# Graph attention in four layers: one-hot blocks compared on VectorE instead of kept in memory, and wider transfers for segment marks and results

## The edit

Layers 0 and 2 compare a ramp of 1 to 128, kept in PSUM, with each edge's node number on VectorE, and so make the one-hot blocks in place; layer 1 does the same with one instruction for each block that also multiplies by the weight. Layer 3 stages the blocks from `ST` as layer 0 did before, on TensorE and ScalarE, through another bank of PSUM. The stores and loads of one-hot blocks are gone. The segment marks lie in memory by group, so that one transfer loads a group's marks, and the results of a group leave in one transfer. (Bookkeeping for the dense fallback is left out below.)

```diff
-        self.S_io = [sem(f"S_io{n}") for n in range(4)]
+        self.ruler = sem("ruler")
...
-        self.seg_d = dr("segments", [T, FW], BF16)
+        self.seg_d = dr("segments", [T // 2, 4, HW], BF16)
...
-        self.S_d = dr("onehot", [T, P, EC])
...
+    def ramp(self):
+
+        return self.bank(1, 128, P)
...
-        self.sp_dma(e, self.seg_d, self.segb, self.seg_in)
-        e.wait_ge(self.seg_in, 16)
+        for half in range(2):
+            self.sp_dma(e, self.seg_d[:, 2 * half:2 * half + 2, :], self.segb[:, 512 * half:512 * half + HW], self.seg_in)
+        e.wait_ge(self.seg_in, 32)
...
-        for half in range(2):
-            self.sp_dma(e, self.d0[half * 2 * H:(half + 1) * 2 * H, b, :],
-                        wide(self.seg_d[2 * n:2 * n + 2, 512 * half:512 * half + HW], 1, H), self.d0_in[b])
+        self.sp_dma(e, self.d0[0:4 * H, b, :], wide(self.seg_d[n], 1, H), self.d0_in[b])
...
-    def sp_S_store(self, e, U):
-        here, there = self.S_part(U)
-        e.wait_ge(self.S_ok, U + 1)
-        self.sp_dma(e, there, here, self.S_io[U % 4])
-
-    def sp_S_load(self, e, U):
-        here, there = self.S_part(U)
-        e.wait_ge(self.S_io[U % 4], 16 * (U // 4))
-        e.wait_ge(self.agg, U - 3)
-        self.sp_dma(e, here, there, self.S_io[U % 4])
-
-    def sp_out(self, e, t):
-        e.wait_ge(self.x_new, 64 + t + 1)
-        self.sp_dma(e, self.io["out"][P * t:P * t + P, :], self.xs[:, t, :], self.out)
+    def sp_out(self, e, n):
+        e.wait_ge(self.x_new, 64 + 2 * n + 2)
+        self.sp_dma(e, self.io["out"].rearrange("(t p) d -> p t d", p=P)[:, 2 * n:2 * n + 2, :],
+                    self.xs[:, 2 * n:2 * n + 2, :], self.out)
...
-            if L.n:
-                for U in range(96 * L.n, 96 * L.n + 4):
-                    self.sp_S_load(e, U)
...
-            for U in range(96 * L.n + 6 * n, 96 * L.n + 6 * n + 6):
-                if L.n == 0:
-                    self.sp_S_store(e, U)
-                elif U + 4 < 96 * (L.n + 1):
-                    self.sp_S_load(e, U + 4)
...
-    def act_stage(self, e, L, t):
-
-        for U in range(3 * (T * L.n + t), 3 * (T * L.n + t) + 3):
-            z, (many, k) = U % 4, self.many(U)
-            if L.n == 0:
-                e.wait_ge(self.staged, U + 1)
-                if U >= 4:
-                    e.wait_ge(self.agg, U - 3)
-                    e.wait_ge(self.S_io[z], 16 * (U // 4))
-                e.activation(self.S_part(U)[0], self.bank(1, 0, P * many), ACT.Copy).then_inc(self.S_ok)
-            else:
-                e.wait_ge(self.S_io[z], 16 * (U // 4 + 1))
-                e.wait_ge(self.p_ok, 2 * (16 + t // 2 + 1))
-                for i in range(many):
-                    o = (k + i) * 2 + t % 2
-                    m = e.activation(self.S[:, z, i, :], self.S[:, z, i, :], ACT.Copy,
-                                     scale=self.pw[:, t // 2 % 2, o:o + 1])
-                m.then_inc(self.S_ok)
+    def act_stage(self, e, t):
+
+        for U in range(3 * (3 * T + t), 3 * (3 * T + t) + 3):
+            many, _ = self.many(U)
+            e.wait_ge(self.staged, U - 9 * T + 1)
+            e.wait_ge(self.agg, U - 3)
+            e.activation(self.S[:, U % 4, 0:many, :].rearrange("p i n -> p (i n)"), self.bank(7, 0, P * many),
+                         ACT.Copy).then_inc(self.S_ok)
...
+            if n >= 2:
+                e.wait_ge(self.S_ok, 3 * T + 6 * (n - 1))
...
+                self.act_stage(e, 2 * n)
+                self.act_stage(e, 2 * n + 1)
...
+        e.tensor_copy(self.ramp(), self.iotaE[:, 1:P + 1]).then_inc(self.ruler)
...
+    def vec_onehot(self, e, L, U):
+
+        t, z, (many, k0) = U // 3 % T, U % 4, self.many(U)
+        e.wait_ge(self.ruler, 1)
+        if U >= 4:
+            e.wait_ge(self.agg, U - 3)
+        if L.n != 1:
+            e.tensor_tensor(self.S[:, z, 0:many, :], wide(self.ramp(), 1, many), wide(self.irel[:, t, k0:k0 + many], 2, P),
+                            ALU.is_equal).then_inc(self.S_ok)
+            return
+        e.wait_ge(self.p_ok, 2 * (16 + t // 2 + 1))
+        for i in range(many):
+            o = (k0 + i) * 2 + t % 2
+            m = e.tensor_scalar(self.S[:, z, i, :], self.ramp(), self.irel[:, t, k0 + i:k0 + i + 1],
+                                self.pw[:, t // 2 % 2, o:o + 1], ALU.is_equal, ALU.mult)
+        m.then_inc(self.S_ok)
...
+            if L.n < 3:
+                self.vec_onehot(e, L, 3 * (T * L.n + t) + u)
             e.tensor_tensor(vv[:, k0:k1], vv[:, k0:k1], wide(p[:, k0:k1, :], 3, L.hd), ALU.mult).then_inc(self.weighed)
...
-            if L.n != 1:
+            if L.n == 1:
+                for U in range(3 * (T + 2 * n), 3 * (T + 2 * n) + 6):
+                    self.vec_onehot(e, L, U)
+            else:
                 self.vec_weigh(e, L, 2 * n)
                 self.vec_weigh(e, L, 2 * n + 1)
...
-        if U:
-            e.wait_ge(self.S_ok, U)
+        e.wait_ge(self.S_ok, U)
         for i in range(many):
             a = P * (k + i)
-            m = e.matmul(self.bank(1, P * i, P), self.ST[:, t, a:a + P], self.identb[:], start=True, stop=True)
+            m = e.matmul(self.bank(7, P * i, P), self.ST[:, t, a:a + P], self.identb[:], start=True, stop=True)
         m.then_inc(self.staged)
...
-        if L.n < 2:
-            e.wait_ge(self.S_ok, U + 1)
-        else:
-            e.wait_ge(self.S_io[z], 16 * (U // 4 + 1))
+        e.wait_ge(self.S_ok, U + 1)
...
 
         for i in range(3):
-            if L.n == 0 and i == 0:
-                self.pe_stage(e, L, U)
-            if L.n == 0 and i < 2:
+            self.pe_add(e, L, U + i)
+
+    def pe_last_group(self, e, L, n, U):
+
+        x = 5 * (2 * n + 3)
+        self.pe_stage(e, L, U)
+        for i in range(6):
+            if i < 5:
                 self.pe_stage(e, L, U + i + 1)
-            self.pe_add(e, L, U + i)
-
-    def pe_last_group(self, e, L, n, U):
-
-        x = 5 * (2 * n + 3)
-        for i in range(6):
             self.pe_add(e, L, U + i)
```

More of the change, by code:

```diff
@@ L541, in __init__ @@
                 self.eq = u[:, 2 * EC + T * 26:2 * EC + T * 26 + 960].rearrange("p (c s) -> p c s", c=40)
-                self.irt, self.seg = u[0:T, 0:EC], u[0:T, EC:EC + FW]
-                self.segb = u[0:T, EC + FW:EC + FW + FW // 2].bitcast(BF16)
+                self.segb, self.seg = u[0:T, 0:FW // 2].bitcast(BF16), u[0:T, EC:EC + FW]
+                self.irt = u[0:T, 2 * EC + T * 26 + 40 * 24 + 16 - EC:]
         with ExitStack() as own:
@@ L713, in sp_layer @@
                 if n:
-                    self.sp_out(e, 2 * n - 2)
-                    self.sp_out(e, 2 * n - 1)
+                    self.sp_out(e, n - 1)
         if hi == 16:
@@ L720, in sp_layer @@
             if L.n == 3:
-                self.sp_out(e, 30)
-                self.sp_out(e, 31)
-                e.wait_ge(self.out, 16 * T)
+                self.sp_out(e, 15)
+                e.wait_ge(self.out, 16 * 16)
     def gp_look(self, e):
@@ L1001, in act_layer @@
                 continue
-            if L.n < 2:
-                self.act_stage(e, L, 2 * n)
             if L.n == 0:
@@ L1009, in act_layer @@
                     self.act_q1(e, n - 2)
-            if L.n < 2:
-                self.act_stage(e, L, 2 * n + 1)
             if 0 < n < 15:
@@ L1331, in vec_edges @@
         e.wait_ge(self.irt_ok, 1)
+        e.tensor_copy(self.ramp(), self.iotaE[:, 1:P + 1]).then_inc(self.ruler)
+        e.wait_ge(self.irt_ok, 1)
         e.wait_ge(self.v, vs.n)
@@ L1392, in vec_shift @@
         e.wait_ge(self.turned_raw, G + 1)
-        e.wait_ge(self.d0_in[b], 32 * (G // 2 + 1))
+        e.wait_ge(self.d0_in[b], 16 * (G // 2 + 1))
         if G:
@@ L1762, in pe_tile @@
         for i in range(3):
-            if L.n == 0 and i == 0:
-                self.pe_stage(e, L, U)
-            if L.n == 0 and i < 2:
-                self.pe_stage(e, L, U + i + 1)
             self.pe_add(e, L, U + i)
@@ L1771, in pe_last_group @@
         x = 5 * (2 * n + 3)
+        self.pe_stage(e, L, U)
         for i in range(6):
+            if i < 5:
+                self.pe_stage(e, L, U + i + 1)
             self.pe_add(e, L, U + i)
@@ L1817, in _ @@
                     s.sp_layer(e, L3, 0, 16)
[L1818 to L1823, removed]
         @block.gpsimd
@@ L1839, in _ @@
                     e.nop().then_inc(halt)
-                    e.wait_ge(halt, 5)
+                    e.wait_ge(halt, 4)
                     general.gpsimd(e)
```

## What the kernel has to compute

```python
h = jnp.maximum(_layernorm(x, axis=-1), 0.0)
x = x + _L0_gnn_ref(h, adj, L0_gnn_W, L0_gnn_a)
...
e = s_i[:, None, :] + s_j[None, :, :]
e = jax.nn.leaky_relu(e, negative_slope=0.2)
e = jnp.where((adj == 0)[:, :, None], -jnp.inf, e)
alpha = jax.nn.softmax(e, axis=1)
out = jnp.einsum('ijh,jhd->ihd', alpha, Wh).reshape(n, heads * d)
...
scores = jnp.einsum('hnd,hmd->hnm', q, k) / np.sqrt(HEAD_DIM)
scores = scores + mask[None, :, :]
attn = jax.nn.softmax(scores, axis=-1)
ctx = jnp.einsum('hnm,hmd->hnd', attn, v)
```

## The kernel as it stood

| | us |
|---|---|
| median of three runs | 2159.39 (2157.97 to 2161.56) |
| the profiled execution, its own time | 2164.32 |
| its span in the profile | 2162.5 |
| TensorE matmuls, busy | 1403.8 (65%) |
| VectorE, busy | 1349.8 (62%) |
| GpSimd, busy | 1284.6 (59%) |
| ScalarE, busy | 669.5 (31%) |

### One profiled run, no edit

One profiled execution on the slowest core, in us unless ns is written; L12 is line 12 of the kernel. 1 busy time (PEld: TensorE's weight loads), 2 busy tenths in 40 slices (PEclk: granted clock), 3 DMA queues, 4 the chain that ended last, 5 costly groups with the idle time before them and its releaser, 6 DMA issues.

```text
span 2162.5 us, 25032 instructions
## 1 busy us (share of the span) xinstructions
PE 1403.8 (65%) x8310; PEld 1026.5 (47%) x8310; DVE 1349.8 (62%) x2895; ACT 669.5 (31%) x1358; POOL 1284.6 (59%) x1299
## 2 busy tenths in 40 slices
PE   3656224677777625767777437877778477777776
PEld 2434223555555414555555334555555255555555
DVE  3768897777878522333333245655556289999997
ACT  6777350433333313444444202222222100000000
POOL 0000077777777067777775277777773477777771
PEclk9555556888888757887888568989989788888898
DMA  9997035565656145565555246666664578888883
GB/s 375 405 372 260 14 95 141 164 178 167 175 168 171 53 122 150 164 168 163 162 162 158 74 130 178 188 186 191 193 187 143 180 250 280 274 272 268 268 269 111
DMA packets 206533, 412.48 MB, mean 191 GB/s; under 512 B 37594, under 2 KB 85536, under 8 KB 206400
## 3 DMA queue, kind: packets, MB, share of 16 engines
q0 software_dynamic: 71680, 213.24, 35.6%
q1 hardware_dynamic: 117056, 176.46, 23.7%
q10 hardware_dynamic: 17664, 21.12, 2.8%
HBM read 357.85 MB, written 52.86 MB: 190 GB/s over the span
## 4 chain that ended last, share of the span: by engine, by line
POOL 34%; PE 23%; DVE 17%; issue 15%; ACT 7%; DMA 2%; SPq 1%; ACTq 0%; POOLq 0%; DVEq 0%
POOL s_gb L773 34%; PE ps L1705 11%; PE ps L1617 5%; DVE s_gb L1441 3%; ACT s_a L805 2%; PE ps L1655 2%; DVE s_F L1398 2%; DVE s_F L1396 2%; DVE s_ST L1286 2%; PE ps L1683 1%; PE ps L1666 1%; DVE s_sc L1384 1%; DMA s_adj<-in_adj_dram 1%; ACT s_tb L876 1%; PE ps L1599 1%
## 5 line engine op out<-in xcount | busy, mean ns | idle before, releaser
L773 POOL DMA_INDIRECT s_gb<-s_tab,s_ji x1280 | 1280.4, 1000 | 585.3 <-issue 384.5
L1705 PE MATMUL ps<-s_gb,s_S 128*128 128x260 f32 (+1 forms) x2560 | 716.6, 440 | 58.6 <-issue 30.3
L1705 PEld LDWEIGHTS ps<-s_gb,s_S 128*128 128x128 f32 x2560 | 556.5, 224 | 163.1 <-DVE s_gb L1441 33.0
L1441 DVE TENSOR_TENSOR s_gb<-s_gb,ps 128x1024 f32<-128x1024 f32 (+1 forms) x288 | 278.4, 1034 | 10.5 <-ACT ps L978 10.5
L1617 PE MATMUL ps<-s_wx,s_hT 128*128 128x264 f32 (+2 forms) x512 | 220.2, 565 | 77.2 <-ACT s_tb L911 35.9
L1354 DVE TENSOR_TENSOR s_sc<-s_sc,s_gb 128x80 f32<-128x80 f32 (+1 forms) x48 | 10.8, 226 | 349.9 <-DMA s_gb<-s_tab,s_ji 347.5
L1666 PE MATMUL ps<-s_ident,s_sc 128*16 128x128 f32 (+1 forms) x384 | 71.9, 341 | 233.6 <-DVE s_sc L1359 233.4
L1655 PE MATMUL ps<-s_qs,s_ST 128*128 128x256 bf16 x960 | 156.7, 328 | 47.5 <-DVE s_tmp L1380 33.4
L1617 PEld LDWEIGHTS ps<-s_wx,s_hT 128*128 128x128 f32 x512 | 108.9, 235 | 139.7 <-ACT s_tb L913 44.6
L1666 PEld LDWEIGHTS ps<-s_ident,s_sc 128*16 128x16 f32 (+1 forms) x384 | 36.8, 103 | 255.8 <-DVE s_sc L1359 241.8
L1655 PEld LDWEIGHTS ps<-s_qs,s_ST 128*128 128x128 fp8e4 x960 | 108.9, 117 | 92.1 <-DVE s_tmp L1380 43.0
(11 more groups left out here) (188 smaller groups left out, 1647.5 us busy)
## 6 DMA issues: line engine op xcount, KB each, us to landing
s_adj<-in_adj_dram SPq DMA_DIRECT2D x32, 2048.0 KB, 14.9
s_S<-s_onehot SPq DMA_DIRECT2D x192, 256.0 KB
s_gb<-s_tab,s_ji POOLq DMA_INDIRECT x1280, 3.6
s_onehot<-s_S SPq DMA_DIRECT2D x64, 256.0 KB
s_S<-s_onehot SPq DMA_DIRECT2D x96, 128.0 KB
s_tab<-s_tb ACTq DMA_DIRECT2D x32, 260.0 KB, 3.7
s_tab<-s_tb ACTq DMA_DIRECT2D x32, 256.0 KB, 4.4
s_q<-s_qs SPq DMA_DIRECT2D x16, 384.0 KB, 3.2
```

Of the source, the lines that this page charges most:

```text
L773: e.indirect_dma_start(gb[:, 0, k, :], None, self.tab_d[L.n], bass.IndirectOffsetOnAxis(ap=self.idx[:, t, k:k + 1], axis=0)).then_inc(self ...
L1441: e.tensor_tensor(vv[:, k0:k1], vv[:, k0:k1], wide(p[:, k0:k1, :], 3, L.hd), ALU.mult).then_inc(self.weighed)
L1705: m = e.matmul(o, self.S[:, z, i, :], g4[:, 0, k, lo:lo + o.shape[1]], start=(k == 0), stop=(k == KT - 1))
```

## A guess before measuring

The prediction took the gathers on GpSimd to set most of the order, about 26 us a pair of tiles. It summed 2159.4 + 4 (layer 0) + 1 (layers 1 and 2) + 10 + 1 (layer 3) = 2175 us, range 2138 to 2205.

## On the chip

The edit cost 1.1% of the run time.

The changed kernel takes 2185.96 us (median of six runs, 2182.82 to 2188.7) against 2160.47 us of the kernel before on the same chip: a ratio of 1.0113, with a 95% interval of 1.0099 to 1.0128. It is slower by about 1.1%. The profiled execution took 2184.1 us, with a span of 2182.3.

A forecast was written before the change was run, and what follows sets the result against it.

The forecast's parts named there:

- Slower, 2175 us, range 2138 to 2205: Whole kernel: predicted time and range; chance 0.58 of slower by over 0.2%, 0.12 within 0.2%, 0.30 faster by over 0.2%.
- The one-hot transfers are worth little: DMA queues: freeing about 84 MB of stored and reloaded one-hot blocks gains little by itself, since every gather stays.
- Layers 1 and 2 have VectorE to spare: Layers 1 and 2: gathers keep their pace despite VectorE compares in layer 2; +1 us for the two drains together.
- Layer 3's staging, 10 us plus 1 in the last drain: Layer 3: staging on TensorE takes 2.7 us a pair, 0.6 shows; about 10 us, plus 1 in the last drain.
- Layer 0 within some 10 us, on balance +4: Layer 0: 54 us of VectorE compares against relief of TensorE staging and ScalarE copies; on balance +4 us.
- The other side, about 2140 us: Layer 0 held by TensorE's staging gets back some 20 us, layer 3's staging fits idle time; faster by over 0.2%: 0.30.

## Afterwards

### Why the prediction was right, and which of its terms was too small

The measured cause: the change put compares on VectorE in layer 0, where VectorE had no wait for gathers that they could fill, and staging on TensorE in layer 3, ahead of products that VectorE waits for; and it took away only transfers that the pace of no layer hung on. The kernel went from 2160.47 to 2185.96 us. With layer 0's blocks made on TensorE and ScalarE again it took 2177.69 us, with no staging in layer 3 2176.95 us, and with both 2163.59 us beside 2163.69 us of the kernel before: the two places are the whole loss, some 11 us in layer 0 and some 12.5 us in layer 3.

**Slower, 2175 us, range 2138 to 2205.** The direction was right and the time lies in the range; the size was 11 us short. The range also held times below the kernel before, so lying in it says little. By parts, the forecast added 16 us and 25.5 were measured; most of the gap is layer 0.

**The one-hot transfers are worth little.** Right, but the reason holds for two layers only. The forecast reasoned that the gathers pace the layers at about 26 us a pair, by their issue on GpSimd and not by the bytes. In layers 1 and 2 they do: VectorE waits for gathered rows in 15 of 16 groups (144.1 us in layer 2 before the change). In layer 0 it waits for none, since its groups start 84 us behind the gathers, and in layer 3 a pair takes 27.1 us before and 27.8 after, with GpSimd waiting at times for a buffer. The traffic fell from 412.48 to 328.57 MB, and DMA engines' share in layer 3 from 0.79 to 0.67, yet a gather takes 1008 ns after 1000 before. One engine did wait for these transfers, ScalarE in layer 1 (56.2 us in 32 waits); with that wait gone layer 1 changed by -1.9 us. The kernel without these transfers and without the two added costs is no faster than the kernel before.

**Layers 1 and 2 have VectorE to spare.** Right. The forecast allowed 1 us for both; in the traces they change by -1.9 and +2.0 us. VectorE's wait for gathered rows in layer 2 fell from 144.1 to 79.6 us and took up the compares. A second compare in layer 2 added 56 us to VectorE and 6.5 us to the time. The trace can't place these 6.5 us: from layer 2's first gather to layer 3's it shows 472.4 us, where the changed kernel has 467.8 and four other kernels with one compare there have 468.8 to 473.9.

**Layer 3's staging, 10 us plus 1 in the last drain.** Right in mechanism and close in size: some 12.5 us came back when the staging was taken out. VectorE's waits for the expanded queries and the turned scores grew by 11.2 us (25.0 to 33.9, 10.2 to 12.5) and fell back to 24.8 and 10.2. The steps to the 10 us were weaker. The forecast put staging at 2.7 us a pair, let a third of it hide ahead of the first sums and little of the rest, and yet counted only 0.6; two thirds of 2.7 would be 1.8. The trace shows that more hid. TensorE had 20.5 us of added work and 11.0 us of waits for ScalarE's copies of staged blocks, and its wait for the weighed rows fell by 20.0, from 21.4 to 1.4 us. The 11.5 us that are left are 0.7 a pair, so the near hit was in part luck.

**Layer 0 within some 10 us, on balance +4.** This is the term that was mis-sized: it measured about 11 us (9.8 between the two traces). The forecast counted 54 us of compares on VectorE, set the relief of TensorE and ScalarE against them without working out its worth, and expected most of it to be gained. The traces show what the relief was worth. VectorE had waited 57.9 us for the sums, and 50.5 us of that went away; the compares brought 47.4 us of work. These two nearly cancel.

What the forecast did not have is that TensorE, with less to do, ran at a lower granted clock there (a mean of 0.79 after 0.84 from 400 to 690 us), and VectorE's other wait, for the turned scores, grew from 21.2 to 31.7 us. The whole growth goes with the clock: that wait was 1.40 us in each of 13 groups before, and after it ran from 1.47 us, in a group where the ten matmuls ahead of it ran at nearly full clock, to 2.48 us where they ran at half of it; the excess over 1.40 adds up to 10.6 us. But no run changed the clock alone, and the whole of layer 0's loss can't be put down to it. The group with the shortest such wait still took 25.12 us, where VectorE waited 0.6 us for a free buffer instead; the groups with the longest took 25.44, and a group before the change 24.5 on average. So how layer 0's loss splits between the compares and the clock stays open. That VectorE had no room left there is shown: a second compare there added 57 us of VectorE work and 58 us to the time. With the blocks made on TensorE and ScalarE again, both waits were back at their old lengths (60.2 and 21.0 us) and the time was some 11 us shorter.

**The other side, about 2140 us.** It needed layer 0 to be held by TensorE's staging, with 20 us to give back. Half of its condition was true: VectorE did wait for TensorE there, and TensorE's sums sat behind its staging. But the compares on VectorE (47.4 us) are about as long as the wait that they ended (50.5 us), so nothing was given back.

One rule of the Trainium skill could have made another case. The page "GPSIMD Engine Reference", in section 1, "Specifications", says that GpSimd shares its SBUF interfaces with VectorE and contends with VectorE instructions in a 2-port performance mode or with two inputs in SBUF. By it, more VectorE work could lengthen the gathers, which pace layers 1 and 2. The trace agrees on the contention, for one instruction: of the 68 gathers over 1.1 us in the kernel before (from the first scores on), 60 overlap the second scan of a group, whose inputs both lie in SBUF. But that scan is in both kernels. The new compares read the ramp from PSUM; in the changed kernel 59 of 83 such gathers overlap the scan, and the other 24 take 1.11 to 1.41 us. A gather takes 1008 ns on average, 8 more than before; in the kernel with compares in layers 1 and 2 and the loss undone it takes 1002. So contention of gathers is not the cause of the loss.

### What to carry to other kernels

Before moving work to another engine, find for each stage which engine's idle time is real and which wait it would replace: layer 2 took 56 us more VectorE work for 6.5 us, layer 0 took 57 for 58. A wait that the move ends is a gain only as far as it is longer than the work that moves in; here 50.5 us of waiting went and 47.4 us of work came, and another wait grew by 10.5 as the relieved engine's clock fell. Taking transfers away pays only where something on the path waits for them; here only ScalarE did, for 56.2 us in layer 1, and the end of that wait gained nothing that can be measured.

### What the runs showed of the hardware that was not expected

**Scans and gathers.** The longest gathers come once a group and start within VectorE's second scan. In the kernel before, from the first scores on, 62 gathers started within a second scan and took 1.88 us on average; 53 started within a first scan and none took over 0.95 us. GpSimd and VectorE in layer 1 of the changed kernel:

```profile
831.34 0.95 POOL L749 DMA_INDIRECT s_gb<-s_tab,s_ji  x1 [0.30 <-issue]
832.59 2.35 POOL L749 DMA_INDIRECT s_gb<-s_tab,s_ji  x1 [0.30 <-issue]
835.24 0.95 POOL L749 DMA_INDIRECT s_gb<-s_tab,s_ji  x1 [0.30 <-issue]
```

```profile
830.65 1.74 DVE L1364 TENSOR_TENSOR_SCAN s_F<-s_d,ps 4x768 f32<-4x768 bf16 x1 [0.46 <-PE ps L1656]
832.42 1.75 DVE L1366 TENSOR_TENSOR_SCAN s_F<-s_d,s_F 4x768 f32<-4x768 bf16 x1
```

The gather that starts within the second scan takes 2.35 us instead of 0.95, and the next start is late by that; the first scan, with one input in PSUM, leaves the gathers beside it as they are. That the place of the scan's inputs is the reason was not tried by a run.

**Less work, lower clock.** With staging gone from layer 0, TensorE's mean granted clock from 400 to 690 us, inside the layer, was 0.79 (0.84 before), and 0.75 in the run with the compare doubled; with staging back it was 0.84. The kernel without staging in layer 3, whose layer 0 is that of the changed kernel, has 0.79 too. (The means of 0.80 and 0.77 in the wider stretches above also hold the layer's start and drain; by them that same kernel has 0.80, so they do not separate the two.) All of these are means over a stretch in which the clock changes between its two levels, 1.2 and 2.4 GHz. The work of TensorE ahead of the turned scores, which VectorE waits for, took longer where it met the lower level. From the chain that ended last, before and after (start, us, what):

```profile
661.93 0.65 PE ps L1599 x4
662.58 0.67 PE ps L1666 x6
```

```profile
700.57 0.91 PE ps L1589 x4
701.48 1.29 PE ps L1656 x6
```

The same ten matmuls took 1.32 us and then 2.20 (in another group of the changed kernel 0.66 and 0.89, 1.55 in all). The order of the work ahead of the scan is the same in both kernels, and the wait is 1.40 us in each of 13 groups before and up to 2.48 us after, 10.6 us more in all; so the 10.5 us of longer waits are this, as far as the traces tell.

**A narrow compare is dear.** In layer 1 one block of 128 columns, compared and multiplied in one instruction with two scalars for each partition, has a mean of 402 ns (106.1 us of busy time for 320 of them is 332 ns each, since neighbours overlap), while the plain compare makes four such blocks in 683.
